# A graph convolution with residual and layer norm: the second product begins with its transposed part

## The diff under test

The order of the second product becomes: the first transposed unit, u's turns, the other four transposed units and their packed tail, half of tile 0, y's turns, and the rest of tiles 0 to 7 in a row. The rows 8, 9 and T are thus the first three outputs. The PSUM banks, the ring's unit numbers and the order of work on ScalarE and VectorE follow.

```diff
-    OUTS = [0, 1, 2, 3, 8, 9, T, 4, 5, 6, 7]
-    EARLY = 4
+    OUTS = [8, 9, T, 0, 1, 2, 3, 4, 5, 6, 7]
-    U_TURNED = {T: 4, 8: 5, 9: 6}
-    TILE_BANK = (7, 0, 1, 2, 7, 3, 4)
-    Y_BANK = (3, 4, 5, 6)
+    U_TURNED = {T: 0, 8: 1, 9: 2}
+    TILE_BANK = (3, 4, 5, 6, 7, 0, 1)
+    Y_BANK = (4, 5, 6, 7)
-    LAST_BANK = (5, 6, 7)
+    LAST_BANK = (2, 3, 4)
     def unit(i, h):
-        return 2 * i + h + (NY if i >= EARLY else 0)
+        return NY + 2 * i + h
     def unit_y(j):
-        return 2 * EARLY + j
+        return j
...
@@ ScalarE
             at_high(2)
+            at_high(3)
             for m in LAST_ACC:
                 u_high(m)
-            for n in range(3, unit(EARLY, 0) + 3):
+            for n in range(4, 8):
                 at_high(n)
...
-            for n in range(unit(EARLY, 0) + 3, unit(LAST, 1) + 1):
+            for n in range(8, unit(LAST, 1) + 1):
                 at_high(n)
...
@@ VectorE
             at_low(2)
+            at_low(3)
             for m in LAST_ACC:
                 u_low(m)
-            at_low(3)
-            for j in range(EARLY):
-                at_low(2 * j + 4)
-                residual(j)
-                at_low(2 * j + 5)
-                normalise(j)
-            for n in range(2 * EARLY + 4, unit(EARLY, 0) + 3):
+            for n in range(4, 8):
                 at_low(n)
             for f in range(1, FT, 2):
                 dve.wait_ge(y_acc, f + 1)
                 nc.vector.tensor_copy(y_sum(f), bank[Y_BANK[f]][:, 0:RW]).then_inc(y_out_dve, 1)
-            n = unit(EARLY, 0) + 3
-            at_low(n)
-            residual(4)
-            at_low(n + 1)
-            normalise(4)
...
+            at_low(8)
+            at_low(9)
+            residual(0)
+            normalise(0)
+            residual(1)
+            normalise(1)
+            at_low(10)
+            residual(2)
+            normalise(2)
+            for i in range(LAST):
+                residual(position(i))
+                if unit(i + 3, 0) <= unit(LAST, 1):
+                    at_low(unit(i + 3, 0))
+                normalise(position(i))
+                if unit(i + 3, 1) <= unit(LAST, 1):
+                    at_low(unit(i + 3, 1))
...
@@ TensorE
             pe.wait_ge(u_lo_done, G1)
-            half(0, 0)
-            pe.wait_ge(consts, 2)
-            pe.wait_ge(u_out_act, FT // 2)
-            pe.wait_ge(u_out_dve, FT // 2)
-            for m in LAST_ACC:
-                turn(U_TURNED[m], rows(m), u_sum, (m - G1) * P).then_inc(u_turned, 1)
-            half(0, 1)
-            half(1, 0)
-            pe.wait_ge(u_packed, 64)
-            pe.wait_ge(at_packed, 32)
-            tail(0)
-            half(1, 1)
-            tail(1)
-            for i in range(2, EARLY):
-                half(i, 0)
-                half(i, 1)
-                tail(i)
             for j in range(NY):
                 pe.wait_ge(h_hi_done, unit_y(j) + 1)
                 pe.wait_ge(h_lo_done, unit_y(j) + 1)
                 for k in range(j * KY, (j + 1) * KY):
+                    pe.wait_ge(u_lo_done, U_ORDER.index(k) + 1)
                     for f in range(FT):
                         ins = product_t(...)
                 ins.then_inc(h_done, 1)
+                if j == 0:
+                    pe.wait_ge(u_out_act, FT // 2)
+                    pe.wait_ge(u_out_dve, FT // 2)
+                    for m in LAST_ACC:
+                        turn(U_TURNED[m], rows(m), u_sum, (m - G1) * P).then_inc(u_turned, 1)
+            pe.wait_ge(u_packed, 64)
+            pe.wait_ge(at_packed, 32)
             for f in range(FT):
                 packed_product_t(bank[Y_BANK[f]][:, 0:RW], u_slot(T), f, False, True).then_inc(y_acc, 1)
-            pe.wait_ge(res_done, position(0) + 1)
-            half(EARLY, 0)
-            pe.wait_ge(res_done, EARLY)
+            pe.wait_ge(u_lo_done, NT)
+            half(0, 0)
             pe.wait_ge(y_out_act, FT // 2)
             pe.wait_ge(y_out_dve, FT // 2)
             for i in (8, 9, T):
                 turn(Y_TURNED[i], P, y_sum, out_row(i) - SW).then_inc(sum_done, 1)
-            half(EARLY, 1)
-            tail(EARLY)
-            for i in range(EARLY + 1, LAST):
+            half(0, 1)
+            tail(0)
+            for i in range(1, LAST):
+                if TILE_BANK[i] in Y_TURNED.values():
+                    pe.wait_ge(res_done, TILE_BANK[i] + 1)
                 half(i, 0)
                 half(i, 1)
                 tail(i)
```

More of the change, by code:

```diff
@@ L419, in at_source @@
         def at_source(n):
[L420 to L423, removed]
+            if n < NY:
+                return AT[:, n * KY:(n + 1) * KY, SW:N]
+            i, h = divmod(n - NY, 2)
             return AT[:, h * KH:(h + 1) * KH, i * P:(i + 1) * P]
         def at_part(w, n):
-            if 0 <= n - unit_y(0) < NY:
+            if n < NY:
                 return slot3(w, n).rearrange("p (k c) -> p k c", c=RP)[:, :, 0:RW]
@@ L869, in half @@
                 for k in range(h * KH, (h + 1) * KH):
-                    if i == 0:
-                        pe.wait_ge(u_lo_done, U_ORDER.index(k) + 1)
                     ins = second(i, k, bank[TILE_BANK[i]][:, :], k == 0, False)
@@ L924, in _ @@
             pe.wait_ge(h_lo_done, unit(LAST, 1) + 1)
-            pe.wait_ge(res_done, position(EARLY) + 1)
+            pe.wait_ge(res_done, position(1) + 1)
             nc.tensor.matmul(last_sum(2), slot_k(w_hi, LAST, 0), u_hi[:, 0, DH:D], start=True,
```

## The program it belongs to

```python
def adjacent_mat(adj):
    adj = adj + jnp.eye(adj.shape[0])
    deg = jnp.sum(adj, axis=1)
    dinv = jnp.where(deg > 0, deg ** (-0.5), 0.0)
    return dinv[:, None] * adj * dinv[None, :]

s = adjacent_mat((adj + adj.T) * 0.5)
y = adj @ s          # the kernel computes adj @ (s @ x)
y = y @ x
return _layernorm(x + y, axis=-1)
```

## Where the time went without the edit

| | before |
|---|---|
| time, median of 3 runs | 173.09 us (173.02 to 173.56) |
| profiled execution: its time | 172.96 us |
| profiled execution: its span | 171.2 us |
| TensorE matmul busy | 165.1 us, 96% of the span |
| VectorE busy | 106.2 us, 62% |
| ScalarE busy | 53.2 us, 31% |
| VectorE busy in 100 to 115 us (tiles 0 to 3) | 9.77 us |
| VectorE busy in 120 to 135 us (transposed part) | 3.88 us |
| VectorE busy in 140 to 155 us (after y's turns) | 11.55 us |

### Profiler output for the unedited kernel

One profiled execution on the slowest core, in us unless ns is written; L12 is line 12 of the kernel. 1 busy time (PEld: TensorE's weight loads), 2 busy tenths in 40 slices (PEclk: granted clock), 3 DMA queues, 4 the chain that ended last, 5 costly groups with the idle time before them and its releaser, 6 DMA issues.

```text
span 171.2 us, 2314 instructions
## 1 busy us (share of the span) xinstructions
PE 165.1 (96%) x849; PEld 145.0 (85%) x849; DVE 106.2 (62%) x208; ACT 53.2 (31%) x76; POOL 23.5 (14%) x42
## 2 busy tenths in 40 slices
PE   6999999999999999999999999999999999999990
PEld 6988888888888888999988888889999988888880
DVE  6798996978998239285146178455312347677542
ACT  2144444434442339282137221111132311110002
POOL 2213431432441000000000011010000001211101
PEclk9999999999999999999999999999999999999999
DMA  5999999999982900003002004311210001441111
GB/s 158 400 413 412 406 407 411 409 244 289 413 235 60 298 0 0 4 13 84 0 0 59 16 0 123 123 61 65 68 56 0 0 4 61 123 123 61 61 65 63
DMA packets 9276, 24.77 MB, mean 145 GB/s; under 512 B 1302, under 2 KB 1814, under 8 KB 9264
## 3 DMA queue, kind: packets, MB, share of 16 engines
q1 hardware_dynamic: 8832, 24.03, 41.1%
q10 hardware_dynamic: 432, 0.58, 1.0%
HBM read 20.32 MB, written 2.88 MB: 136 GB/s over the span
## 4 chain that ended last, share of the span: by engine, by line
PE 96%; DVE 1%; POOL 0%; issue 0%; ACT 0%; POOLq 0%; ACTq 0%
PE bank L766 12%; PE bank L768 12%; PE bank L767 12%; PE bank L829 10%; PE bank L838 10%; PE bank L833 10%; PE bank L779 7%; PE bank L777 7%; PE bank L778 7%; PE bank L763 4%; PE bank L773 2%; PE bank L772 2%; PE bank L789 2%; PE bank L784 1%; PE bank L783 1%
## 5 line engine op out<-in xcount | busy, mean ns | idle before, releaser
L483 ACT ACTIVATE w_hi<-AT 128x640 fp32r<-128x640 f32 (+1 forms) x21 | 15.5, 742 | 42.8 <-PE bank L768 30.9
L766 PE MATMUL bank<-u_hi,w_hi 128*128 128x512 f32 (+1 forms) x65 | 25.3, 389 | 0.0
L768 PE MATMUL bank<-u_hi,w_lo 128*128 128x512 f32 (+1 forms) x65 | 25.1, 386 | 0.0
L767 PE MATMUL bank<-u_lo,w_hi 128*128 128x512 f32 (+1 forms) x65 | 25.1, 386 | 0.0
L637 DVE TENSOR_TENSOR w_lo<-AT,w_hi 128x640 fp32r<-128x640 f32 (+1 forms) x21 | 17.2, 823 | 10.2 <-ACT w_hi L483 10.1
L396 POOL TENSOR_TENSOR rstd<-mv,mhalf 128x1 f32<-128x1 f32 x11 | 6.0, 550 | 109.6 <-DVE mv L657 109.6
L829 PE MATMUL bank<-v_hi,w_hi 128*128 128x512 f32 x72 | 17.9, 391 | 0.0
L838 PE MATMUL bank<-v_hi,w_lo 128*128 128x512 f32 x72 | 17.8, 389 | 0.0
L833 PE MATMUL bank<-v_lo,w_hi 128*128 128x512 f32 x72 | 17.8, 389 | 0.0
L833 PEld LDWEIGHTS bank<-v_lo,w_hi 128*128 128x128 f32 x72 | 13.5, 188 | 2.8
L838 PEld LDWEIGHTS bank<-v_hi,w_lo 128*128 128x128 f32 x72 | 13.5, 188 | 2.9
(11 more groups left out here) (94 smaller groups left out, 292.3 us busy)
## 6 DMA issues: line engine op xcount, KB each, us to landing
AT<-in_adjt SPq DMA_DIRECT2D x9, 677.0 KB, 16.8
xs<-in_x SPq DMA_DIRECT2D x21, 256.0 KB, 4.4
ring_early<-in_adj SPq DMA_DIRECT2D x7, 677.0 KB, 17.2
out<-xs SPq DMA_DIRECT2D x11, 256.0 KB, 2.0
ring_own<-in_adj SPq DMA_DIRECT2D x2, 677.0 KB, 11.3
ring_own<-in_adj SPq DMA_DIRECT2D x2, 256.0 KB, 3.9
t_hi<-t_hi SPq DMA_DIRECT2D x2, 253.9 KB
ring_own<-in_adj SPq DMA_DIRECT2D x1, 338.5 KB
```

The costliest lines, as they stand in the source:

```text
L483: nc.scalar.activation(at_part(w_hi, n), at_source(n), ACT.Copy).then_inc(h_hi_done, 1)
L766: nc.tensor.matmul(dst, hi, v_high, start=first, stop=False)
L767: nc.tensor.matmul(dst, hi, v_low, start=False, stop=False)
L768: return nc.tensor.matmul(dst, lo, v_high, start=False, stop=last)
```

## A guess before measuring

TensorE was taken to bound the changed stretch, about 86 to 166 us; with no instruction added or removed and no new wait, the terms summed to zero: 173.1 us, range 172.6 to 173.7 us.

## On the chip

New time over old: 1.0014, so close to no change.

| | before | after |
|---|---|---|
| time, median of 20 runs | 173.06 us (172.88 to 173.65) | 173.34 us (173.19 to 173.75) |
| ratio | | 1.0014, 95% interval 1.0007 to 1.0020 |
| profiled execution: time, span | 172.96 us, 171.2 us | 173.19 us, 171.4 us |
| start of the second product | 86.405 us | 86.632 us |
| first to last matmul start of the second product | 80.118 us | 80.118 us |

By the medians the change makes the kernel 0.28 us slower, a ratio of 1.0014: within 0.3%, but clear of the noise, since the interval lies above 1.

The account below looks back on a forecast made before the run.

Parts of the forecast that it names:

- That TensorE sets the time, and that a new order of the same instructions adds nothing but waits: From about 86 to 166 us TensorE sets the time; reordering its unchanged instructions sums to zero unless a wait opens.
- The turns of u have what they need, and their results come in time: Near 90.0 us u's transposes find sums copied by 87.1; tiles split by 93.2 us, needed near 102: no wait.
- The copies of y's sums lie behind the first half of tile 0: Before y's transposes, 1.1 us of copies on VectorE fit behind that half's 3.4 us of matmuls: no wait.
- VectorE delivers every split unit in time, the tightest the first half of tile 3, ready near 125 us and needed near 130 us: After three turned tiles of about 3.2 us each, VectorE still splits later units before TensorE needs them: no wait.
- The route to a slower kernel that the prediction named: VectorE, held by the turned tiles, delivers a split unit 1 us late, for 174.1 us; chance of slower 0.09.
- Less crowding on VectorE is worth nothing: Behind the first half of tile 3 VectorE is less crowded than before, but off the path: no gain.

## Review

### Why the prediction was right, and where a step of it failed

**The cause of the measured 0.28 us.** The four transposed units and the packed tail behind u's turns, 104 matmuls of 330 columns, run in most executions at a pitch of 153.3 ns in place of 150.0. That is 0.344 us, of which 0.03 us come back at the next unit: the second product is 80.425 us long and not 80.118. It was seen only where the turns stand inside the transposed part, with 330-column matmuls on both sides. Here "turns" are the twelve 128-column transposes in a row, and the pitch is the mean distance of two starts. Shown by:

| turns and their neighbours | pitch of the 330-column matmuls | second product | time, ratio to the kernel before |
|---|---|---|---|
| the new order, first trace | 150.0 ns | 80.118 us | 173.34 us, 1.0014 (20 runs) |
| the new order, second trace | 153.3 ns | 80.425 us | 173.50 us, 1.0017 |
| the new order with a low part of pass 1 in two pieces | 153.3 ns | 80.425 us | 173.37 us, 1.0015 |
| the new order with the half of tile 0 behind the turns | 150.0 ns | 80.092 us | 173.05 us, 0.9998 |
| the new order with the half of tile 0 ahead of the turns | 150.0 ns | 80.118 us | 173.14 us, 1.0001 |
| the old order | 150.0 ns | 80.118 us | 173.06 us |
| the old order with a low part of pass 1 in two pieces | 150.0 ns | 80.098 us | 173.08 us, 0.9992 |
| the old order, extra turns ahead of the transposed part | 150.0 ns | 81.465 us | 174.44 us, 1.0085 |
| the old order, the same turns inside the transposed part | 153.3 ns | 81.765 us | 174.99 us, 1.0105 |

Of the five traces with turns between 330-column matmuls (the fifth is the new order with extra work on VectorE) four have the slower pitch; of the five others none has. Only two of these others have turns straight ahead of 330-column matmuls, with 512-column ones before the turns, so that the condition on what comes before them rests on those two traces and on the times. The times of the new order with the half of tile 0 ahead of the turns bear it out (11 runs, interval of the ratio 0.9990 to 1.0012); those of the old order with extra turns, four runs against six, do so less firmly.

Why TensorE falls into the slower pitch stays open. The two kinds of stretch begin alike, within a few nanoseconds: in the seven traces with turns straight ahead of 330-column matmuls, the first step from start to start is 236 ns in the three that then settle to the quicker pitch, and 234 or 235 ns in the four that settle to the slower one. In the quicker ones the steps soon come 147 and 153 ns in turn (146 and 154 in one), in the slower ones 153, 153 and 154. No run changed that first step by itself.

How often it happens was traced in five executions only. The times say a little more: none of the 32 runs of the changed kernel was below 173.19 us, while 28 of the 49 runs of the kernel before that were made beside them were. If the start varies alike in both, executions at the quicker pitch are few.

**That TensorE sets the time, and that a new order of the same instructions adds nothing but waits.** Right on the first half: TensorE holds 96% of the chain of waits in both orders and no new wait opened. The second half is the step that failed. The prediction gave the 330-column matmul one price, 0.15 us, wherever it stands, and summed the reorder to zero. The price depended on the neighbours: 153.3 ns and not 150.0 for the 104 matmuls behind the turns, so that the sum was short by 0.3 us. (Its price for twelve transposes, about 1.5 us, was also a little high, 1.35 us by the run with one more set of them, but their number is the same in both orders.) The forecast, 173.1 us in a range of 172.6 to 173.7 and most likely within 0.3%, still held the 173.34 us, since the missed term is 0.18% of the time: the number was right because the term is small, not because it was foreseen.

**The turns of u have what they need, and their results come in time.** Right. The last copy of the sums was over at 87.33 us and the turns began at 90.23 us; u's tiles were split by 93.64 us, and the unit that reads them began at 102.34 us.

**The copies of y's sums lie behind the first half of tile 0.** Right: they took 1.10 us on VectorE, to 107.85 us, and y's turns began at 110.60 us. The turned tiles took VectorE some 3.0 us each and not 3.2.

**VectorE delivers every split unit in time, the tightest the first half of tile 3, ready near 125 us and needed near 130 us.** Right: ready at 124.31 us, begun at 130.32 us. The margin was tested, in one run: 12.25 us of extra work on VectorE at that point made TensorE wait 6.2 us, so that 6.05 us were hidden. The route to a slower kernel that the prediction named, a unit 1 us late, did not happen: by the margin it would have taken some 7 us of more work, an estimate.

**Less crowding on VectorE is worth nothing.** Right. From 140 to 155 us it was busy 7.95 us and not 11.55, and at the same pitch the second product is 80.118 us long in both orders, so nothing was gained by it.

**The first pair of traces misled.** It showed the difference of 0.23 us in pass 1, at a wait for the low part of contraction tile 1, and an equal second product. Over ten traces the second product began between 86.29 and 86.80 us: in the old order's four between 86.29 and 86.56, in the new order's four between 86.45 and 86.80, and in the two with the half of tile 0 moved at 86.39 and 86.44. With that low part made in two pieces the new order took 173.37 us and the old one 173.08 us, 0.29 us apart as before. Four traces an order are too few to say that the new one starts no later. Against it speaks that moving one half of tile 0, behind the start, was enough to bring the time back (173.05 and 173.14 us).

### What to carry to other kernels

Where TensorE is never idle, a new order of the same matmuls can still cost time. Compare the distance of starts, divided by the number of matmuls, for each stretch, since neither idle time nor the chain of waits shows it. Don't put short transposes into a run of matmuls of one narrow shape without looking at the pitch behind them; a half of 512-column matmuls right ahead of them or right behind them kept it here, on two traces and 22 runs. And take more than one trace of a kernel whose difference is a few tenths of a per cent: here the first trace of the slower kernel was of an execution that didn't have the loss.

### What the runs showed of the hardware that was not expected

- A stream of 330-column matmuls with a weight load each has two steady pitches at the same granted clock of 1.00: 150.0 and 153.3 ns. Whichever had begun was kept to the end of the stretch, over 100 matmuls. At that clock the 512-column stream settled to 226.7 ns in every trace, and the 256-column one at the end to 120.0.
- The Trainium skill, in "TensorE: Matmul & The Clock Gate", section "Back-to-back issue gap", gives N / 2.4 + 2.5 ns for an isolated matmul at the full clock, and says that in a stream of weight loads and matmuls both set the spacing, with about 131 ns for 512 columns. The formula would make 330 columns 140 ns and 512 columns 215.8 ns, estimates from that page. The measured 150.0, 153.3 and 226.7 ns are above all of these figures, and the measurements decide.
- The printed length of a matmul moves with its pitch: 309 or 314 ns in the quicker stream, 315 to 318 in the slower. The Trainium skill, in "Perfetto Trace Analysis", section "Tensor Engine Instruction (MATMUL, LD_WEIGHTS)", says that the profiler reports the start and estimates the end. That fits taking the pitch from starts, as here; no run here tests it.
- In the one run in which TensorE waited 6.2 us inside a stretch at granted clock 1.00, the wait cost 1.65 us more: the granted clock fell to 0.50 (1.2 GHz) in it and came back only at about 140 us, eight matmuls later. Most of these were 427 ns apart in place of 227.
